# Output projection of an attention block as three products of rounded parts

## The diff under test

ScalarE's eviction of ps_attn writes the high part (float32r) instead of float32. VectorE reads ps_attn again, subtracts the high part and writes the low part, between the fourth head's score reduction and the small work of the step. The output weights are split once, in the first step, by ScalarE (high) and GpSimd (low). TensorE makes three products where it made one, and waits for the low part.

```diff
@@ -120,6 +120,7 @@
         wv = [sb("wv_hi", [E, HEADS, D], F32R), sb("wv_lo", [E, HEADS, D], F32R)]
         bias = sb("bias", [P, 3, PAIRS])
         wo = sb("wo", [P, PAIRS, E])
+        wo_parts = [sb("wo_hi", [P, PAIRS, E], F32R), sb("wo_lo", [P, PAIRS, E], F32R)]
         bo = sb("bo", [E, 1])
         bo_all = sb("bo_all", [E, 1])
         wr_sb, wk_sb, wv_sb = sb("mix_wr", [E, E]), sb("mix_wk", [E, E]), sb("mix_wv", [E, E])
@@ -157,7 +158,8 @@
         total = sb("total", [P, GROUP, QB])
         inv_total = sb("inv_total", [P, GROUP, QB])
         probsT = sb("probsT", [P, GROUP, CAUSAL])
-        attnT = sb("attnT", [P, 2, PAIRS_PER, TOKENS])
+        attnT_hi = sb("attnT_hi", [P, 2, PAIRS_PER * TOKENS], F32R)
+        attnT_lo = sb("attnT_lo", [P, 2, PAIRS_PER * TOKENS], F32R)
 
         ps_head = [bank(f"ps_head{k}") for k in range(GROUP)]
         ps_attn = bank("ps_attn")
@@ -208,7 +210,10 @@
         probsT_dve = sem("probsT_dve")
         probsT_act = sem("probsT_act")
         pv_done = sem("pv_done")
-        attnT_done = sem("attnT_done")
+        attnT_hi_done = sem("attnT_hi_done")
+        attnT_split = sem("attnT_split")
+        wo_hi_done = sem("wo_hi_done")
+        wo_split = sem("wo_split")
         out_done = sem("out_done")
         y_done = sem("y_done")
 
@@ -320,6 +325,10 @@
                     pool.tensor_tensor(x_step[:], xnT[:, 1:], xnT[:, 0:TOKENS],
                                        ALU.subtract).then_inc(step_done, 1)
                 norm_head(s, 1)
+                if s.number() == 0:
+                    pool.wait_ge(wo_hi_done, 1)
+                    pool.tensor_tensor(wo_parts[1][:], wo[:], wo_parts[0][:].bitcast(F32),
+                                       ALU.subtract).then_inc(wo_split, 1)
 
             run(pool, step_work)
 
@@ -327,10 +336,11 @@
         def _(pe):
             pe.wait_ge(consts_ready, CONSTS)
 
-            def split_product(out, weights, acts):
+            def split_product(out, weights, acts, first=True, last=True):
                 parts = ((0, 0), (0, 1), (1, 0))
                 for n, (a, b) in enumerate(parts):
-                    mm = pe.matmul(out, weights[a], acts[b], start=(n == 0), stop=(n == len(parts) - 1))
+                    mm = pe.matmul(out, weights[a], acts[b], start=first and n == 0,
+                                   stop=last and n == len(parts) - 1)
                 return mm
 
             def side_work(s, i):
@@ -401,14 +411,19 @@
             def out_work(s):
                 u = s.back(2)
                 if u.batch():
-                    wait(pe, attnT_done, u.groups())
+                    wait(pe, attnT_split, u.groups())
+                    if u.number() is not None and u.number() == 0:
+                        pe.wait_ge(wo_split, 1)
                     if u.t == 0:
                         wait(pe, y_done, u.count(1, 0))
                         if u.number() == 0:
                             pe.wait_ge(bo_done, 1)
                     for j in range(PAIRS_PER):
-                        mm = pe.matmul(ps_out[:, 0:TOKENS], wo[:, PAIRS_PER * u.t + j, :], attnT[:, u.t % 2, j, :],
-                                       start=(u.t == 0 and j == 0), stop=(u.t == STEPS - 1 and j == PAIRS_PER - 1))
+                        pair = PAIRS_PER * u.t + j
+                        cols = slice(j * TOKENS, (j + 1) * TOKENS)
+                        mm = split_product(ps_out[:, 0:TOKENS], [w[:, pair, :] for w in wo_parts],
+                                           [a[:, u.t % 2, cols] for a in (attnT_hi, attnT_lo)],
+                                           first=pair == 0, last=pair == PAIRS - 1)
                     if u.t == STEPS - 1:
                         mm.then_inc(out_done, 1)
 
@@ -418,7 +433,7 @@
                     for k in (DVE_HEADS[-1], ACT_HEADS[-1]):
                         wait(pe, copied(k), u.copies(k))
                     wait(pe, v_ready, u.count(4, 2 if u.t < 2 else 4))
-                    wait(pe, attnT_done, u.back(1).groups())
+                    wait(pe, attnT_split, u.back(1).groups())
                     for j in range(PAIRS_PER):
                         first = j * TOKENS
                         for b, (queries, cols) in enumerate(((slice(first, first + TOKENS), slice(0, TOKENS)),
@@ -514,7 +529,7 @@
                 u = s.back(2)
                 if u.batch():
                     wait(act, pv_done, u.groups())
-                    act.copy(attnT[:, u.t % 2, :, :], ps_attn[:]).then_inc(attnT_done, 1)
+                    act.copy(attnT_hi[:, u.t % 2, :], ps_attn[:]).then_inc(attnT_hi_done, 1)
                 exp_head(s, 0)
                 side_work(s, 0)
                 exp_head(s, 1)
@@ -530,6 +545,9 @@
                     act.wait_ge(small_in, 16 * SMALL_LOADS)
                 if s.number() == -1:
                     upper_weights(2)
+                if s.number() == 0:
+                    act.wait_ge(weights_in, 16 * WEIGHT_LOADS)
+                    act.copy(wo_parts[0][:], wo[:]).then_inc(wo_hi_done, 1)
 
             run(act, step_work)
 
@@ -576,6 +594,13 @@
                     wait(dve, turned, u.heads(k))
                     wait(dve, pv_done, u.back(1).groups())
                     dve.tensor_copy(probsT[:, k, :], ps_head[k][:, 0:CAUSAL]).then_inc(probsT_dve, 1)
+
+            def split_attn(s):
+                u = s.back(2)
+                if u.batch():
+                    wait(dve, attnT_hi_done, u.groups())
+                    dve.tensor_tensor(attnT_lo[:, u.t % 2, :], ps_attn[:], attnT_hi[:, u.t % 2, :].bitcast(F32),
+                                      ALU.subtract).then_inc(attnT_split, 1)
 
             def mix_work(s):
                 if s.t == 0 and s.batch(-1):
@@ -626,6 +651,7 @@
                 top_head(s, 1)
                 top_head(s, 2)
                 top_head(s, 3)
+                split_attn(s)
                 mix_work(s)
                 invert_head(s, 0)
                 copy_head(s, 0)
```

## What the kernel has to compute

```python
xn = _layernorm(x)
qkv = einsum('bse,ehd->bshd', xn, qkv_w) + qkv_b
q, k, v = split(qkv, 3, axis=-1)
logits = einsum('bqhd,bkhd->bhqk', q, k) / sqrt(64)
probs = softmax(where(tril, logits, large_negative))
attn = einsum('bhqk,bkhd->bqhd', probs, v)
out = einsum('bqhd,hde->bqe', attn, out_w) + out_b
xr, xk = (mu * xn + (1 - mu) * shifted(xn) for mu in (mu_r, mu_k))
ffn = sigmoid(xr @ W_r.T) * (square(relu(xk @ W_k.T)) @ W_v.T)
y = x + out + ffn
```

## Where the time went without the edit

| | |
|---|---|
| time, median of 3 runs (lowest to highest) | 550.83 us (548.61 to 550.99) |
| the profiled execution, its span | 549.37 us, 547.5 us |
| TensorE busy | 520.2 us, 95% |
| ScalarE busy | 438.7 us, 80% |
| VectorE busy | 381.7 us, 70% |
| GpSimd busy | 178.5 us, 33% |
| chain that ended last, TensorE's share | 87%, of it the output product L410 10% |
| output product L410, matmul | 65.8 us, 256 records, 379 ns each |
| eviction of ps_attn L517, ScalarE | 37.5 us, 64 times, 586 ns each |
| granted clock of TensorE | full in all forty slices |

### One profiled run, no edit

How to read it: one execution, slowest core, us unless ns; L and a number is a source line. 1 busy time by engine, 2 the same in 40 slices (tenths; PEclk the granted TensorE clock), 3 DMA queues, 4 the chain that set the end, 5 groups by cost and what they waited for, 6 DMA issues and landing times.

```text
span 547.5 us, 15739 instructions
## 1 busy us (share of the span) xinstructions
PE 520.2 (95%) x4176; PEld 428.5 (78%) x4176; DVE 381.7 (70%) x2170; ACT 438.7 (80%) x1546; POOL 178.5 (33%) x365
## 2 busy tenths in 40 slices
PE   3899999999999999999999999999999999999997
PEld 2687888878887877878878877878878878877875
DVE  2857767767767767767667767768768667767755
ACT  4878879879788788879879788788879879789774
POOL 3223333323243233334224233233334324233222
PEclk9999999999999999999999999999999999999999
DMA  6000000100000000000000000000000001000000
GB/s 197 2 10 3 10 21 0 29 0 29 0 0 29 0 29 0 1 28 0 29 0 29 0 0 29 0 29 0 0 29 0 29 0 29 0 0 19 2 21 11
DMA packets 11455, 8.78 MB, mean 16 GB/s; under 512 B 1456, under 2 KB 11056, under 8 KB 11440
## 3 DMA queue, kind: packets, MB, share of 16 engines
q1 hardware_dynamic: 10864, 8.59, 5.3%
q10 hardware_dynamic: 576, 0.01, 0.1%
HBM read 6.50 MB, written 2.10 MB: 16 GB/s over the span
## 4 chain that ended last, share of the span: by engine, by line
PE 87%; ACT 5%; issue 5%; DVE 1%; DMA 1%; POOL 0%; SPq 0%; ACTq 0%
PE ps_side L333 27%; PE ps_head L386 17%; PE ps_attn L428 16%; PE ps_head L398 12%; PE ps_out L410 10%; ACT probs L501 2%; ACT qk L478 2%; PE ps_side L369 2%; PE ps_side L373 1%; PE ps_side L370 1%; DMA wqkv<-qkv_w 1%; PE ps_out L448 0%; DVE probs L569 0%; POOL probs L295 0%; DVE scores L552 0%
## 5 line engine op out<-in xcount | busy, mean ns | idle before, releaser
L501 ACT ACTIVATE probs<-scores,neg_top 128x128 f32<-128x128 f32 (+1 forms) x512 | 229.6, 455 | 65.0 <-DVE neg_top L552 64.9
L295 POOL TENSOR_TENSOR probs<-probs,inv_total 128x128 f32<-128x128 f32 (+1 forms) x256 | 125.5, 511 | 329.8 <-DVE inv_total L562 329.8
L552 DVE CUSTOM_DVE_ANT_0 scores<-ps_head,mask 128x128 f32<-128x128 f32 (+1 forms) x512 | 152.9, 352 | 97.1 <-issue 97.1
L478 ACT ACTIVATE qk<-ps_side,bias 128x256 f32<-128x256 f32 x256 | 105.3, 463 | 3.4 <-PE ps_side L333 3.4
L398 PE MATMUL ps_head<-ident,probs 128*128 128x128 f32 x768 | 104.6, 273 | 0.3 <-DVE neg_top L552 0.2
L428 PE MATMUL ps_attn<-probsT,v 128*64 128x256 f32 (+1 forms) x1024 | 97.3, 332 | 7.5 <-issue 7.5
L386 PE MATMUL ps_head<-qk 64*128 64x256 f32 (+1 forms) x1024 | 102.4, 340 | 0.0
L578 DVE COPY probsT<-ps_head 128x384 f32<-128x384 f32 x192 | 99.0, 543 | 4.1 <-PE ps_head L398 3.7
L428 PEld LDWEIGHTS ps_attn<-probsT,v 128*64 128x64 f32 x1024 | 65.6, 136 | 45.8 <-DVE probsT L578 18.7
L501 ACT ACTIVATION_READ_ACCUMULATOR probs<-scores,neg_top 128x1 f32 x512 | 101.0, 197 | 0.0
L386 PEld LDWEIGHTS ps_head<-qk 64*128 64x128 f32 x1024 | 84.1, 189 | 17.2 <-issue 11.2
(11 more groups left out here) (65 smaller groups left out, 646.7 us busy)
## 6 DMA issues: line engine op xcount, KB each, us to landing
x_in<-x SPq DMA_DIRECT2D x16, 128.0 KB, 2.2
x_res<-xT SPq DMA_DIRECT2D x16, 128.0 KB, 2.3
outT<-y SPq DMA_DIRECT2D x16, 128.0 KB, 1.8
wqkv<-qkv_w SPq DMA_DIRECT2D x2, 384.0 KB, 4.7
wqkv<-qkv_w SPq DMA_DIRECT2D x1, 768.0 KB, 6.9
wo<-out_w SPq DMA_DIRECT2D x1, 512.0 KB, 7.3
mix_wr<-w_r SPq DMA_DIRECT2D x1, 64.0 KB, 6.5
mix_wk<-w_k SPq DMA_DIRECT2D x1, 64.0 KB, 6.3
```

The source lines that it names most:

```text
L295: last = pool.tensor_tensor(block_probs, block_probs, inv_total[:, k, b:b + 1].to_broadcast([P, width]), ALU.mult)
L478: last = act.activation(qk[:, p, cols], out[:, cols], ACT.Identity, bias=bias[:, n, p:p + 1])
L501: last = act.activation(probs[:, s.t % 2, k, cols], scores[:, k, cols], ACT.Exp, bias=neg_top[:, k, b:b + 1], scale=-1.0, accum_out=total[ ...
L552: last = dve.tensor_tensor_reduce(scores[:, k, cols], ps_head[k][:, cols], mask[:, cols], -D ** -0.5, HIGHEST, ALU.add, ALU.min, neg_top[: ...
```

## Timing with the edit

About level: a run takes 0.35% more time than it did.

| | before | after |
|---|---|---|
| time, median of 13 runs each | 550.74 us | 552.29 us |
| ratio after / before, 95% interval | | 1.0035 (1.0026 to 1.0044) |
| profiled execution, its span | 549.37 us, 547.5 us | 552.46 us, 550.7 us |
| TensorE busy | 520.2 us | 513.0 us |
| VectorE busy | 381.7 us | 413.6 us |

The change costs 0.35%: 1.55 us between the medians, 1.9 us between the means from which the ratio is taken, which leave out one slow run before of 2873.49 us. The first group shows the page's costliest groups of the kernel after: line, engine, operation, then busy us, mean ns of one, and the idle time ahead with its releaser.

What follows compares the result with a forecast made beforehand. The prediction took TensorE to set the steady time, except where it waits for ScalarE in third and fourth steps. It added 2.9 us (steady part) and 1 us (weight split) to 550.8, near 554.5, rounded to 554 us; range 549 to 559.

Steps and rivals of the forecast that it cites:

- the 3.9 us that were added up: Whole kernel: +2.9 us over 16 batches plus about 1 us near the start, added to 550.8 us.
- three outcomes: Whole kernel's time against the kernel before: faster 0.15, within 0.5% 0.38, slower 0.47.
- The first step of a batch loses 0.28 us.: First step: subtraction pushes probsT copies back 0.6 us against 0.43 us slack; with 0.1 us signal, a 0.28 us loss.
- The products gain 0.05 us per step.: Output product, each step: six products of rounded parts take about 0.81 us instead of 0.86, gaining 0.05, at best 0.15.
- The second and third step still have room.: Second and third step: the pushed-back copies still fit (second: 225.53 against 226.41), so each gains 0.05 us.
- The fourth step is set by ScalarE's copy of one head's transposed probabilities.: Fourth step: ScalarE's copy, ending at 209.47, is last before and after, so no change.
- Steady part, +0.18 us per batch and 2.9 us in all.: Steady batches: +0.28 in the first step less 0.10 in others, +0.18 us per batch, +2.9 us over 16.
- Splitting the output weights costs 1 us.: Near the start: splitting the output weights on ScalarE once adds about 1 us.
- The strongest way to the other side, 544 us if the subtraction fits into the slack,: All steps: products take 0.7 us, subtraction fits slack; 0.15 us gained in three of four steps, 7 us; faster 0.15.

## Review

### Why the prediction was right, and where only its sum was

The time lies in the range and on the side that was forecast (554 us, between 549 and 559; 552.29 measured, against 550.74). That the number came so near is in part luck: the 3.9 us that were added up for the steady part and for splitting the weights did not arise, and 2.0 us at the end of the kernel, which had not been counted, stood in their place. Of its three outcomes the forecast gave most to a loss of over 0.5% (0.47); the 0.35% measured falls to the one within 0.5% (0.38). Its own terms add up to 554.7 us, not 554.5. The main cause of the measured loss is VectorE's new subtraction of the low part: with it left out and all else of the change kept, the kernel took 542.73 us, and with it alone added to the old kernel 557.02 us, against 550.2 us of the old kernel beside them. In the change the subtraction costs 9.6 us (552.29 - 542.73), 0.45 us of it in the first step of each batch (8.31 to 8.76 us; a batch takes four steps) and most of the rest at the end; the shorter products give back 7.5 (550.21 - 542.73). But the loss did not lie where the prediction had put most of it.

- *The first step of a batch loses 0.28 us.* Right: 8.47 us became 8.76. The subtraction holds VectorE for 0.60 us (686 ns from start to end), as forecast from other copies, and pushes the copies of the transposed probabilities past the output product. Two small misses cancel: in TensorE's timeline the attention product of the old kernel started at 218.04 us, so the copies, ending at 217.68, had 0.36 us of slack where 0.43 was taken, and their signal took 0.04 us where 0.1 was taken. With 1.1 us of other work taken from ahead of the copies the step took 8.31 us, and the kernel 545.27 us. The Trainium skill (VectorE: DVE Perf Modes, "Why PSUM operands drop a tier") caps an operation in float32 with a PSUM operand at the 1x mode; its formula for a two-operand float32 addition, (N + 151) / 0.96 ns, in "The TRN2 errata — SBUF-src ops pay a fixed extra latency per instruction", would give an estimate of 691 ns for 512 columns. The trace agrees with 686 ns.
- *The products gain 0.05 us per step.* This is the term that was mis-sized: the six products of rounded parts that replace two in float32 take 0.71 us on the chain of waits, not the 0.81 of the forecast, against 0.86 us for the two. The forecast halved the 1.62 us that twelve such products of queries and keys took, and with it took along half of their start. The first two of the twelve, in TensorE's timeline before:

```profile
212.53 0.39 PE L333 MATMUL ps_side<-xnT_hi,wq_hi 128*128 128x256 f32 x1
212.76 0.28 PE L333 MATMUL ps_side<-xnT_lo,wq_hi 128*128 128x256 f32 x1
```

The first ends at 212.92 us, 0.32 us behind the product of scores ahead of it (212.60), the second 0.12 us later, as do all others. So 0.20 us of the 1.62 is the start, and half of it the 0.10 us by which the term was off. Behind the value products, which are of the same kind, the output products need no such start: in the first and second step all six end 0.12 us apart. Where nothing else was last, a step gained 0.15 to 0.17 us. The Trainium skill (FP8 and Floating Point Precision, "TensorE Precision Notes") says that true float32 takes four passes through the array; the traces do not show passes, but the times would fit: 0.43 us for a float32 product of 256 columns (0.86 / 2), 0.12 us for one of rounded parts, a ratio of 3.6.
- *The second and third step still have room.* Right: they lost nothing to the subtraction alone (8.30 and 8.40 us with it as without it), and in the change they gained 0.16 and 0.17 us.
- *The fourth step is set by ScalarE's copy of one head's transposed probabilities.* Right: 7.75 us in the old kernel, in the change, with the subtraction alone and without it. With the small work moved behind the copies too, that copy moved ahead of the third head's exponentials let the step fall to 7.47 us.
- *Steady part, +0.18 us per batch and 2.9 us in all.* Wrong in sum: 32.91 us became 32.89, because two gains of 0.16 and 0.17 us meet one loss of 0.29.
- *Splitting the output weights costs 1 us.* Wrong: alone it changed the time by nothing (ratio 0.9998, 0.9988 to 1.0008); it fell into time in which ScalarE waited.
- *The end of the kernel* was not in the sum at all, and there the loss is: with no scores or side jobs left to run beside it, the subtraction stands in the chain from the attention product to the last output product. The last steps took 2.0 us longer; with the subtraction left out in the last three steps alone the kernel took 549.69 us, 2.6 us less.
- *The strongest way to the other side, 544 us if the subtraction fits into the slack,* named the right condition: without the subtraction the kernel took 542.73 us, and with room made for it ahead of the copies 545.27 us.

### What to carry to other kernels

A shorter product pays only in the steps where the product, and not an eviction beside it, is what ends last; so count the slack of each step by itself, and the first and last steps of the kernel too, where nothing hides the new work. When new work has to go ahead of something that is waited for, look for other work there that isn't: three moves in the order of VectorE and ScalarE (small work behind the copies, ScalarE's copy early, VectorE's copies one after the other) made the change worth 6.9 us (543.00 to 536.11 us) where it had cost 1.55. An idle stretch is no free place if another engine is waiting for what follows it: with the subtraction put into VectorE's idle time ahead of the score reductions, on which ScalarE waits, the kernel took 565.72 us, 13 us more than with it behind them.

### What the runs showed of the hardware that was not expected

While TensorE had work, its granted clock fell once, in the profile of the changed kernel alone: it was 0.57 on average from 28.9 to 30.3 us and 0.50, the lower of its two levels (1.2 of 2.4 GHz), from 30.3 to 31.6 us, and back at 1.00 by 33.5 us. Just before, in both profiles, TensorE had made 16 products of a single column (1.84 us). The first attention product took 2.72 us at the fallen clock and 1.52 us without. In the eleven other profiles the same products were not followed by a fall, so what decides it stays open.

A second point: the releaser that the profile names behind a wait for several engines was wrong in the fourth step of a batch: it named VectorE's copies, which ended at 210.66 us, and ScalarE's copy ended at 210.91, 0.09 us ahead of the product that waited. Moving ScalarE's copy took 0.28 us off the step, which shows it.
